# Indirect transfers without an index bound in a graph network kernel

## The chip, the cores and the metric

The kernel runs on one core of one Trainium2 chip. The time is the device time of one execution in microseconds; three runs of the kernel before are given by their median. The profile is of one further execution.

## The reference

The reference applies two graph layers to 10,000 nodes with 1024 features each. There are 12,500 edges (1250 random ones in both directions, and one from each node to itself), sorted by destination.

- The first layer is attention: RMS norm, a projection to 256, and two more projections `xl` and `xr`. Each edge's message is `xl[src] + xr[dst]`, its score a leaky ReLU times a weight vector in each of 4 heads. Scores are put through a softmax over each destination's edges, and the weighted sum of `xl[src]` is projected back to 1024. A layer norm of input plus result follows.
- The second is a network of three rounds on 256 features. In each, every node adds up its neighbours, `agg = segment_sum(h[src], dst)`, and `h` becomes `h + relu(layernorm(mlp(h + agg)))`. A projection in front, one behind, and layer norms surround it.

## The kernel before, in words

Nodes are padded to `ROWS` = 10,240, 80 tiles of 128 rows. Edges are put into 98 *items* of 128 slots each (`ITEMS_U`), 97 full and one with 84, since 97 x 128 + 84 = 12,500; 44 slots of the last item are padding. A *pair* is one item with one tile whose edges it holds; 176 pairs (`PAIRS`) in 44 *quads* of four cover all.

The kernel is a row of stages. Each opens a block in which every engine has its own program, and ends with a barrier of all engines. In order:

- `place_edges` (line 208) computes each edge's slot. It fills the tables of slots in HBM with blank values: `PAD_SRC` as node number for both the source and the destination of a padded slot, and -1 as row of a padded pair.
- `attention_inputs` (line 358) computes `xl` and `xr` for all nodes, a stage of matmuls. Beside it POOL scatters the edges into the tables: 100 times two indirect transfers with 125 indices each (line 634), waiting for all at the end.
- `attention_scores` (line 642) gathers, for each item, 128 rows of 1 KB of `xl` (line 746) and of `xr` (line 749). Buffers hold two batches of four items; from the third batch on POOL waits until VectorE has added up the batch two before (`message_done`). SyncE waits for each gather's semaphore and counts it in `ready` (line 724), for which VectorE's addition (line 840) waits. Scores, maxima per pair (`tops`, line 868) and the tables of maxima follow on TensorE, VectorE and ScalarE.
- `attention_sums` and `network_inputs` have no indirect transfer.
- Three times `add_neighbours` (line 1520) and `layer` (line 1646). In `add_neighbours` POOL gathers the 128 source rows of `h` for each of the 98 items (line 1565), up to 12 in flight (`RH`): it waits for `ready` of the item 12 before, which SyncE counts when a gather has landed (line 1553). TensorE waits once per quad, for the comparison masks of VectorE, for the quad's last item in `ready` and for the bank that ScalarE fills, and then multiplies mask by rows for four pairs (line 1586). ScalarE evacuates a tile when its last pair is done (line 1604).
- `network_outputs` (line 1870) has the last two projections and ends the kernel.

Every indirect transfer has `bounds_check` set to the last valid row of its table and `oob_is_err=False`: an index past the bound is skipped, and nothing is copied for it. A padded slot points to row `ROWS`, one past the last, so its 44 rows are skipped in the last gather of each sequence. The buffers of the last item are cleared beforehand (lines 732 and 1560).

Of the kernel before, what the change touches and what calls it, by code (L numbers as in the profile page):

```python
# [13 lines left out]
P = 128  # L14
# [18 lines left out]
ROWS = GROUPS * GROUP  # L33
# [14 lines left out]
ITEMS_U = -(-EDGES // P)  # L48
PAIRS = ITEMS_U + NARROW_TILES - 1
# [5 lines left out]
MAGIC = 12582912.0  # L55
BIG = float(2.0 ** 100)
FIRST_SEM = 160
PAD_SRC = ROWS


class Done:
# [75 lines left out]
class Stage:  # L137
# [6 lines left out]
    def sb(self, name, shape, dt=F32):  # L144
        return self.ctx.enter_context(self.nc.sbuf_tensor(f"{self.name}_{name}", shape, dt))
# [62 lines left out]
def place_edges(nc, env, src, dst, packed_dram, pointers_dram, item_tiles_dram, moves_dram):  # L208
# [3 lines left out]
    with ExitStack() as ctx:  # L212
# [60 lines left out]
        def _(pool):  # L273
# [10 lines left out]
            nc.gpsimd.memset(zeros[:], 0.0).then_inc(made, 1)  # L284
            nc.gpsimd.memset(no_edge[:], PAD_SRC).then_inc(made, 1)
            nc.gpsimd.memset(no_node[:], -1.0).then_inc(made, 1)
# [71 lines left out]
def attention_inputs(nc, env, x, W_down, Wl, Wr, rms_w, att, xl_dram, xr_dram, packed_dram, pointers_dram,  # L358
# [4 lines left out]
    with ExitStack() as ctx:  # L363
# [11 lines left out]
        moves = sb("moves_sb", [EP, EC, MOVE], I32)  # L375
# [28 lines left out]
        scattered = [stage.gpsimd_dma_sem(f"scattered{i}") for i in range(2)]  # L404
# [14 lines left out]
        @block.sync  # L419
        def _(sp):  # L420
            sp.dma_start(wd_whole[:], W_down.rearrange("(k p) n -> p k n", p=P)).then_inc(weights_in, 16)
            with nc.allow_non_contiguous_dma("a column of weights"):
                sp.dma_start(rw[:], rms_w.rearrange("(k p) -> p k", p=P)).then_inc(weights_in, 16)

            def load(p, u, j):
                t, s = p * 2 + j, u * 2 + j
                if inside(p - 2, T):
                    sp.wait_ge(xt_tp.sem, xt_tp.room(t))
                    sp.wait_ge(sq_done.sem, sq_done.room(t))
                if not isinstance(p, int) or tile_rows(t) == P:  # L430
                    sp.dma_start(x_buf[:, s, :], x[bass.ds(t * P, P), :]).then_inc(x_in[s], 16)
                else:

                    n = tile_rows(t)
                    if n:
                        sp.dma_start(x_buf[0:n, s, :], x[t * P:t * P + n, :]).then_inc(x_in[s], 16)
                    sp.dma_start(x_buf[n:P, s, :], x[0:P - n, :]).then_inc(x_in[s], 16)

            def step(p, u, q):
                load(p, u, 0)  # L440
                load(p, u, 1)
                if isinstance(p, int) and p == 0:
                    sp.dma_start(wlr_whole[:, :, 0:HID], Wl.rearrange("(k p) n -> p k n", p=P)).then_inc(weights_in, 16)
                    sp.dma_start(wlr_whole[:, :, HID:2 * HID], Wr.rearrange("(k p) n -> p k n", p=P)).then_inc(weights_in, 16)
                    sp.dma_start(att_b[:], att.rearrange("h d -> (h d)").partition_broadcast(P)).then_inc(weights_in, 16)
                    sp.dma_start(moves[:], moves_dram).then_inc(weights_in, 16)

            run(sp, T, 2, 0, step, last=2)
# [178 lines left out]

        @block.gpsimd
        def _(pool):
            last = [pool.to_reg(P * n - 1) for n in (ITEMS_U, PAIRS)]  # L630
            pool.wait_ge(weights_in, 96)
            for i in range(EC):
                for w, (table, row, a, b) in enumerate(((packed_dram, 0, 1, 3), (pointers_dram, 3, 4, 5))):
                    pool.indirect_dma_start(  # L634
                        out=table, out_offset=bass.IndirectOffsetOnAxis(ap=moves[:, i, row:row + 1], axis=0),
                        in_=moves[:, i, a:b], in_offset=None, bounds_check=last[w],
                        oob_is_err=False).then_inc(scattered[w], 16)
            for w in range(2):
                pool.wait_ge(scattered[w], EC * 16)


def attention_scores(nc, env, att, xl_dram, xr_dram, packed_dram, pointers_dram, item_tiles_dram):
# [4 lines left out]
    with ExitStack() as ctx:  # L647
# [35 lines left out]
        xl_in = [stage.gpsimd_dma_sem(f"xl_in{u}") for u in range(RB * BATCH)]  # L683
        xr_in = [stage.gpsimd_dma_sem(f"xr_in{u}") for u in range(RB * BATCH)]
# [18 lines left out]
        @block.sync  # L703
        def _(sp):
            sp.dma_start(env.packed[:], packed_dram.rearrange("(p k) c -> p k c", p=P)).then_inc(tables_in, 16)
            sp.dma_start(rows_k[:], pointers_dram.rearrange("(a r e) c -> r a (e c)", a=2, e=P)).then_inc(tables_in, 16)
            sp.dma_start(att_b[:], att.rearrange("h d -> (h d)").partition_broadcast(P)).then_inc(tables_in, 16)
            sp.dma_start(tile_b[:], item_tiles_dram[1, 0:PAIRS].partition_broadcast(P)).then_inc(tables_in, 16)

            def row(q):  # L710
                if q >= RP:
                    sp.wait_ge(away_done.sem, away_done.after(q - RP))
                sp.dma_start(prow[:, q % RP, :], pointers_dram[q * QUAD * P:(q + 1) * QUAD * P, 0].partition_broadcast(P)).then_inc(
                    prow_in[q % RP], 16)

            for q in range(RA):
                row(q)
            for b in range(BATCHES):
                row(b + RA)
                for i in range(b * BATCH, min(b * BATCH + BATCH, ITEMS_U)):  # L720
                    u, turn = i % (RB * BATCH), i // (RB * BATCH)
                    sp.wait_ge(xl_in[u], turn * 16 + 16)
                    sp.wait_ge(xr_in[u], turn * 16 + 16)
                    sp.sem_inc(ready, 1)
            for q in range(BATCHES + RA, QUADS):
                row(q)

        @block.gpsimd
        def _(pool):
            one = pool.to_reg(1.0)  # L730
            last_row = pool.to_reg(ROWS - 1)
            nc.gpsimd.memset(env.part[:, ITEMS_U - 1:BATCHES * BATCH, :], 0.0).then_inc(made, 1)
            nc.gpsimd.tensor_copy(identb[:], env.ident[:]).then_inc(made, 1)
            nc.gpsimd.memset(head_rows[:], 0.0).then_inc(made, 1)
            pool.wait_ge(made, 3)
            for n in range(PIECES):
                nc.gpsimd.affine_select(out=head_rows[:], in_=head_rows[:], compare_op=ALU.not_equal, fill=one, base=-n * HEADS,
                                        pattern=[[-1, HEADS], [0, P]], channel_multiplier=1).then_inc(made, 1)
                pool.wait_ge(made, 4 + n)
            nc.gpsimd.tensor_copy(head_ones[:], head_rows[:]).then_inc(made, 1)  # L740
            pool.wait_ge(tables_in, LOADS)
            for i in range(ITEMS_U):
                u, b = i % (RB * BATCH), i // BATCH
                if i % BATCH == 0 and b >= RB:
                    pool.wait_ge(message_done.sem, message_done.after(b - RB))
                pool.indirect_dma_start(out=env.part[:, i, 0:HID], out_offset=None, in_=xl_dram,
                                        in_offset=bass.IndirectOffsetOnAxis(ap=env.packed[:, i, 0:1], axis=0),
                                        bounds_check=last_row, oob_is_err=False).then_inc(xl_in[u], 16)
                pool.indirect_dma_start(out=xr[:, u, :], out_offset=None, in_=xr_dram,
                                        in_offset=bass.IndirectOffsetOnAxis(ap=env.packed[:, i, 1:2], axis=0),  # L750
                                        bounds_check=last_row, oob_is_err=False).then_inc(xr_in[u], 16)

        @block.tensor
        def _(pe):
# [765 lines left out]
def add_neighbours(nc, env, number, h_dram, weights, rows):  # L1520
# [3 lines left out]
    with ExitStack() as ctx:  # L1524
# [4 lines left out]
        RH = 12  # L1529
# [8 lines left out]
        h_in = [stage.gpsimd_dma_sem(f"h_in{u}") for u in range(RH)]  # L1538
# [16 lines left out]

        @block.gpsimd
        def _(pool):
            last_row = pool.to_reg(ROWS - 1)
            nc.gpsimd.memset(flat[:], 0.0).then_inc(flattened, 1)
            nc.gpsimd.memset(h_src[:, ITEMS_U - 1, :], 0.0).then_inc(cleared, 1)  # L1560
            pool.wait_ge(cleared, 1)
            for i in range(ITEMS_U):
                if i >= RH:
                    pool.wait_ge(ready, i - RH + 1)
                pool.indirect_dma_start(out=h_src[:, i, :], out_offset=None, in_=h_dram,  # L1565
                                        in_offset=bass.IndirectOffsetOnAxis(ap=env.packed[:, i, 0:1], axis=0),
                                        bounds_check=last_row, oob_is_err=False).then_inc(h_in[i % RH], 16)

        @block.tensor
        def _(pe):  # L1570
# [651 lines left out]
```

## Time and profile before

| what | us |
|---|---|
| median of 3 runs | 3621.36 (3619.99 to 3624.97) |
| the profiled execution's own time | 3619.13 |
| its span, first to last instruction | 3617.1 |
| TensorE busy with matmuls | 2975.2 (82%) |
| VectorE busy | 2131.0 (59%) |
| ScalarE busy | 1750.9 (48%) |
| POOL busy | 1475.3 (41%) |

The time of the profiled execution lies 2.0 us above its span. A busy share is an average over stages with different limits. What one stage needs is read from the waits and from the instructions in that stretch. An indirect transfer shows up twice: as a busy instruction of POOL (DMA_INDIRECT), and, later, as the landing of its data.

### The profile page before, as it was taken

How to read it: one execution, taken by the hardware profiler on the slowest of the kernel's cores; microseconds unless marked ns; L12 is line 12 of the kernel's file. 1: busy time of each engine (PE TensorE's matmuls, PEld its weight loads, DVE VectorE, ACT ScalarE, POOL GpSimd, SP SyncE). 2: the span in 40 equal slices, each digit the busy share in tenths (PEclk: the TensorE clock that was granted, in tenths of full speed). 3: DMA queues.
4: the chain of work that ended last, by engine and by line, in shares of the span. 5: the costliest groups of instructions: out<-in, count | busy, mean ns of one | idle time of the engine just before them, and what ended most of it. 6: DMA issues, size and time to landing. Idle time of an engine off the chain costs nothing. (4 is left out here: it accounts for less than half of the span.)

```text
span 3617.1 us, 58441 instructions
## 1 busy us (share of the span) xinstructions
PE 2975.2 (82%) x17260; PEld 2429.1 (67%) x17260; DVE 2131.0 (59%) x3865; ACT 1750.9 (48%) x3559; POOL 1475.3 (41%) x1529
## 2 busy tenths in 40 slices
PE   0899973447674899999999977976987895999998
PEld 0799961113353799999999955754655574888887
DVE  6566657776461555666665523742662475777777
ACT  0566640001142444444444444744654573777777
POOL 0777417660073222222222265357247432333333
PEclk9999985555587899999999999999999997999999
DMA  0555544331454333333333232443343243444443
GB/s 13 162 155 151 154 137 123 109 109 33 134 154 125 117 116 116 116 116 122 122 123 121 88 98 82 140 126 98 105 144 99 85 143 125 148 150 151 150 148 139
DMA packets 245996, 438.44 MB, mean 121 GB/s; under 512 B 36627, under 2 KB 165437, under 8 KB 245846
## 3 DMA queue, kind: packets, MB, share of 16 engines
q1 hardware_dynamic: 158966, 288.02, 25.1%
q0 software_dynamic: 29920, 64.42, 6.7%
q10 hardware_dynamic: 56960, 84.07, 6.3%
q8 instruction: 85, 1.39, 0.2%
q14 instruction: 65, 0.53, 0.1%
HBM read 279.34 MB, written 157.06 MB: 121 GB/s over the span
## 5 line engine op out<-in xcount | busy, mean ns | idle before, releaser
L1219 POOL TENSOR_TENSOR mid_x_buf<-mid_x_buf,mid_bd_b 128x256 f32<-128x256 f32 x320 | 238.3, 778 | 653.4 <-ACT mid_xn L1346 653.4
L1586 PE MATMUL sum_bank<-sum_h_src,sum_sel_l 128*128 x1056 | 272.7, 406 | 105.3 <-SPq L1553 69.6
L1983 POOL TENSOR_TENSOR post_x1o<-post_x1b,post_bb_b 128x1024 f32<-128x1024 f32 x80 | 192.2, 2404 | 379.6 <-DMA post_x1b<-x1b_rows 379.6
L1565 POOL DMA_INDIRECT sum_h_src<-h_rows,packed x294 | 303.2, 1031 | 89.5 <-issue 81.1
L1586 PEld LDWEIGHTS sum_bank<-sum_h_src,sum_sel_l 128*128 128x128 f32 x1056 | 199.1, 198 | 180.1 <-issue 155.8
L1803 POOL TENSOR_TENSOR layer_z<-layer_z,weights_nb_b 128x256 f32<-128x256 f32 x240 | 171.7, 748 | 340.5 <-DVE layer_z L1847 340.5
L1615 DVE TENSOR_TENSOR sum_sel_l<-iota_row,pointers 128x512 f32<-128x512 f32 x132 | 91.2, 695 | 307.5 <-PE sum_bank L1586 296.3
L1475 DVE TENSOR_TENSOR mid_hidT_lo<-mid_hid,mid_hidT_hi 128x256 fp32r<-128x256 f32 x160 | 89.2, 557 | 246.1 <-ACT mid_hidT_hi L1361 246.1
L1713 PE MATMUL layer_a_ps<-layer_zT,weights_wa 128*128 128x512 f32 x480 | 217.9, 597 | 1.3 <-DVE layer_aT_lo L1817 1.3
L577 DVE TENSOR_TENSOR pre_xT_lo<-pre_xT_ps,pre_xT_hi 128x1024 fp32r<-128x1024 f32 x80 | 98.0, 1225 | 162.7 <-ACT pre_xT_hi L512 162.7
L1164 PE MATMUL mid_w_ps<-mid_xnT_hi,mid_w_hi 128*128 128x256 f32 x1280 | 182.7, 286 | 1.3 <-DVE mid_xnT_lo L1439 0.9
L1604 ACT ACTIVATE rows<-sum_bank 128x256 f32<-128x256 f32 x237 | 90.7, 383 | 191.6 <-PE sum_bank L1586 189.6
L1164 PE MATMUL mid_w_ps<-mid_xnT_hi,mid_w_lo 128*128 128x256 f32 x1280 | 179.9, 284 | 0.0
L1164 PE MATMUL mid_w_ps<-mid_xnT_lo,mid_w_hi 128*128 128x256 f32 x1280 | 179.7, 283 | 0.0
L1928 PE MATMUL post_delta_ps<-post_wd_hi,post_dT_hi 128*128 128x512 f32 x640 | 171.8, 390 | 1.1 <-DVE post_x1o L2151 1.1
L1928 PE MATMUL post_delta_ps<-post_wd_hi,post_dT_lo 128*128 128x512 f32 x640 | 171.3, 390 | 0.0
L1928 PE MATMUL post_delta_ps<-post_wd_lo,post_dT_hi 128*128 128x512 f32 x640 | 171.2, 390 | 0.0
L634 POOL DMA_INDIRECT packed_slots<-pre_moves_sb x100 | 121.7, 1217 | 121.2 <-DMA pre_moves_sb<-moves 91.1
L872 DVE TENSOR_REDUCE scores_top<-scores_wide 128x8 f32<-128x1024 f32 x88 | 107.7, 1224 | 103.4 <-PE scores_wide L777 103.3
L1164 PEld LDWEIGHTS mid_w_ps<-mid_xnT_hi,mid_w_hi 128*128 128x128 f32 x1280 | 164.3, 191 | 2.0 <-DVE mid_xnT_lo L1439 1.4
L1164 PEld LDWEIGHTS mid_w_ps<-mid_xnT_hi,mid_w_lo 128*128 128x128 f32 x1280 | 165.2, 192 | 0.0
L1164 PEld LDWEIGHTS mid_w_ps<-mid_xnT_lo,mid_w_hi 128*128 128x128 f32 x1280 | 165.0, 192 | 0.0
(275 smaller groups left out, 7981.2 us busy)
## 6 DMA issues: line engine op xcount, KB each, us to landing
x1b_rows<-mid_x_buf ACTq DMA_DIRECT2D x80, 512.0 KB, 3.4
post_x1b<-x1b_rows SPq DMA_DIRECT2D x80, 512.0 KB, 3.4
pre_x_buf<-in_x_dram SPq DMA_DIRECT2D x79, 512.0 KB, 3.8
mid_x_buf<-in_x_dram SPq DMA_DIRECT2D x79, 512.0 KB, 4.0
out_dram<-post_x1o SPq DMA_DIRECT2D x78, 512.0 KB, 2.6
layer_h_row<-h_rows SPq DMA_DIRECT2D x60, 512.0 KB, 4.4
h_rows<-rows SPq DMA_DIRECT2D x60, 512.0 KB
scores_prow<-pair_pointers SPq DMA_DIRECT2D x44, 256.0 KB, 3.3
```

Source lines behind the costliest of these rows:

```text
L577: v.tensor_tensor(xT[1][:, u, :, j * P:(j + 1) * P], xT_ps[j][:], xT[0][:, u, :, j * P:(j + 1) * P].bitcast(F32), ALU.subtract).then_inc(x ...
L634: pool.indirect_dma_start(out=table, out_offset=bass.IndirectOffsetOnAxis(ap=moves[:, i, row:row + 1], axis=0), in_=moves[:, i, a:b], in_o ...
L872: v.tensor_reduce(top[:, k:k + 2, :].rearrange("p k h -> p (k h)"), wide[d][:].rearrange("p v h e -> p (v h) e"), AX.X, ALU.max).then_inc( ...
L1164: mm = nc.tensor.matmul(out, lhs(a, k), rhs(b, k), start=(a == b == 0 and k == 0), stop=(a == 1 and k == n_k - 1))
L1219: ins = nc.gpsimd.tensor_tensor(x_buf[:, s, n:n + HID], x_buf[:, s, n:n + HID], bd2_b[:, n:n + HID], ALU.add)
L1565: pool.indirect_dma_start(out=h_src[:, i, :], out_offset=None, in_=h_dram, in_offset=bass.IndirectOffsetOnAxis(ap=env.packed[:, i, 0:1], a ...
L1586: nc.tensor.matmul(bank[:, bass.ds(tile & (BANKS - 1), 1), 0:HID], sel[:, k // QUAD % R, u, :], h_src[:, bass.ds(item, 1), :], start=False ...
L1615: nc.vector.tensor_tensor(sel[:, b % R], env.iota_row[:, 0:P].unsqueeze(1).broadcast_to([P, QUAD, P]), pointers[:, b * QUAD:(b + 1) * QUAD ...
L1713: mm = nc.tensor.matmul(a_ps[m][:], wa[:, k, m * P:(m + 1) * P], zT[:, u % 2, k, :], start=(k == 0), stop=(k == KH - 1))
L1803: ins = nc.gpsimd.tensor_tensor(z[:, u, s, :], z[:, u, s, :], nb_b[:], ALU.add)
L1928: mm = nc.tensor.matmul(out, lhs(a, k), rhs(b, k), start=(a == b == 0 and k == 0), stop=(a == 1 and k == n_k - 1))
L1983: nc.gpsimd.tensor_tensor(x1o[:, r, :], x1b[:, u % RB, :], bb_b[:], ALU.add).then_inc(x1o_done.sem, 1)
```

## The change

The bound is left out of all five indirect transfers, with the registers that held it. Padded slots now point to row `ROWS - 1`, a padded node's row that exists in all three tables, so that the 44 padded rows are read where they were skipped. The rest of the kernel stays.

```diff
-PAD_SRC = ROWS
+PAD_SRC = ROWS - 1
...
-            last = [pool.to_reg(P * n - 1) for n in (ITEMS_U, PAIRS)]
...
-                        in_=moves[:, i, a:b], in_offset=None, bounds_check=last[w],
-                        oob_is_err=False).then_inc(scattered[w], 16)
+                        in_=moves[:, i, a:b], in_offset=None).then_inc(scattered[w], 16)
...
-            last_row = pool.to_reg(ROWS - 1)
...
-                                        in_offset=bass.IndirectOffsetOnAxis(ap=env.packed[:, i, 0:1], axis=0),
-                                        bounds_check=last_row, oob_is_err=False).then_inc(xl_in[u], 16)
+                                        in_offset=bass.IndirectOffsetOnAxis(ap=env.packed[:, i, 0:1], axis=0)).then_inc(xl_in[u], 16)
...
-                                        in_offset=bass.IndirectOffsetOnAxis(ap=env.packed[:, i, 1:2], axis=0),
-                                        bounds_check=last_row, oob_is_err=False).then_inc(xr_in[u], 16)
+                                        in_offset=bass.IndirectOffsetOnAxis(ap=env.packed[:, i, 1:2], axis=0)).then_inc(xr_in[u], 16)
...
-            last_row = pool.to_reg(ROWS - 1)
...
-                                        in_offset=bass.IndirectOffsetOnAxis(ap=env.packed[:, i, 0:1], axis=0),
-                                        bounds_check=last_row, oob_is_err=False).then_inc(h_in[i % RH], 16)
+                                        in_offset=bass.IndirectOffsetOnAxis(ap=env.packed[:, i, 0:1], axis=0)).then_inc(h_in[i % RH], 16)
```

## Rows read from the trace of the kernel before

**Rows 1.** Groups of instructions, POOL's indirect ones: busy us, mean ns, idle before.

```profile
L1565 POOL DMA_INDIRECT sum_h_src<-h_rows,packed x294 | 303.2, 1031 | 89.5 <-issue 81.1 <-SPq L1553 7.6 <-POOL sum_h_src L1560 0.8
L634 POOL DMA_INDIRECT packed_slots<-pre_moves_sb x100 | 121.7, 1217 | 121.2 <-DMA pre_moves_sb<-moves 91.1 <-issue 30.2
L634 POOL DMA_INDIRECT pair_pointers<-pre_moves_sb x100 | 121.4, 1214 | 37.7 <-issue 37.7
L749 POOL DMA_INDIRECT scores_xr<-xr_rows,packed x98 | 102.6, 1046 | 30.0 <-issue 30.0
L746 POOL DMA_INDIRECT part<-xl_rows,packed x98 | 100.5, 1026 | 50.4 <-issue 25.3 <-DVE scores_message L840 23.8 <-DMA scores_tile_b<-item_tiles 1.2
```

**Rows 2.** Single lines: ns min/median/max, first and last start; last row L1565's landing.

```profile
L634 POOL DMA_INDIRECT pair_pointers<-pre_moves_sb x100: 1185/1187/2027, 102.5 to 410.5; - x100
...
L749 POOL DMA_INDIRECT scores_xr<-xr_rows,packed x98: 992/998/1921, 531.1 to 811.0; - x98
...
L1565 POOL DMA_INDIRECT sum_h_src<-h_rows,packed x294: 994/998/1506, 2091.2 to 2836.0; - x147
...
DMA to landing us min/median/max: 2.7/2.8/5.6
```

**Rows 3.** Timeline of the first neighbour sum: start us, us, instruction, idle before.

```profile
2091.18 1.18 POOL L1565 DMA_INDIRECT sum_h_src<-h_rows,packed  x1 [0.28 <-POOL sum_h_src L1560]
2092.66 1.00 POOL L1565 DMA_INDIRECT sum_h_src<-h_rows,packed  x1 [0.30 <-issue]
...
2101.44 1.99 PE L1586 MATMUL sum_bank<-sum_h_src,sum_sel_l 128*128 x8 [1.11 <-ACT sum_bank L1593]
...
2103.79 1.99 PE L1586 MATMUL sum_bank<-sum_h_src,sum_sel_l 128*128 x8 [0.36 <-ACT sum_bank L1593]
...
2106.14 1.99 PE L1586 MATMUL sum_bank<-sum_h_src,sum_sel_l 128*128 x8 [0.36 <-SPq L1553]
...
2220.64 1.00 POOL L1565 DMA_INDIRECT sum_h_src<-h_rows,packed  x1 [0.30 <-issue]
...
2223.89 1.99 PE L1586 MATMUL sum_bank<-sum_h_src,sum_sel_l 128*128 x8 [0.54 <-SPq L1553]
...
2225.49 0.81 ACT L1604 ACTIVATE rows<-sum_bank 128x256 f32<-128x256 f32 x2 [0.48 <-PE sum_bank L1586]
```

**Rows 4.** Busy us in three stretches: PE, PEld, DVE, ACT, POOL, clock, DMA share, GB/s.

```profile
95.00:415.00 320.00, 309.58 (x2284) 293.57 (x2285) 193.44 (x356) 191.18 (x305) 243.13 (x200) 0.98 0.55 155
...
525.00:815.00 290.00, 109.66 (x532) 46.81 (x532) 197.34 (x285) 18.39 (x62) 206.33 (x203) 0.50 0.41 120
...
2101.44:2220.00 118.56, 87.72 (x334) 65.07 (x335) 28.59 (x41) 56.94 (x150) 91.42 (x90) 0.94 0.35 99
```

**Rows 5.** Timeline of the score stage, two additions of a batch.

```profile
647.26 1.26 DVE L840 TENSOR_TENSOR scores_message<-part,scores_xr 128x1024 f32<-128x1024 f32 x1 [0.21 <-DVE scores_parts L864]
...
659.38 1.22 DVE L840 TENSOR_TENSOR scores_message<-part,scores_xr 128x1024 f32<-128x1024 f32 x1 [0.21 <-DVE scores_parts L864]
```

**Rows 6.** Line L840, VectorE's addition: durations, starts; its idle before it (us, times).

```profile
L840 DVE TENSOR_TENSOR scores_message<-part,scores_xr x25: 1224/1226/1265, 543.0 to 829.8; 128x1024 f32<-128x1024 f32 x25
...
  SPq L724: 9.7, 4
  DVE scores_parts L864: 4.5, 21
```

**Rows 7.** Waits: who waited for whom, us in total, times, longest us.

```profile
POOL part L732 <- POOLq L162: 112.4, 1, 112.4
...
PE sum_bank L1586 <- SPq L1553: 69.6, 59, 2.7
...
POOL part L746 <- DVE scores_message L840: 23.8, 14, 1.8
```

**Rows 8.** DMA, 2090 to 2228 us (queue 0), then 2222 to 2228 (all).

```profile
q0 software_dynamic: 4704, 12.81, 32.4%
...
DMA packets 48, 0.09 MB, mean 14 GB/s; under 512 B 27, under 2 KB 27, under 8 KB 48
```

## The prediction

> **What bounds the kernel now.** I read the page first for the share of each engine, then the groups of POOL instructions, because every edited instruction is one of POOL's indirect transfers. There are 690 of them, in five groups [rows 1]: 200 scatters of edge indices (L634), 196 gathers for the attention scores (L746, L749) and 294 gathers in the three neighbour sums (L1565). Together they keep POOL busy for 121.7 + 121.4 + 102.6 + 100.5 + 303.2 = 749.4 us, a fifth of the span. So the questions are what one of them costs without the bound, and where POOL is late. The stages are separated by barriers of all engines, so each stage is judged by what ends last in it; the chain of waits on the page shows only the last stage, in which there is no indirect transfer.
>
> Next, the durations of one instruction. They are almost constant: gathers take 998 ns in the median, 992 to 994 at the least, and scatters 1187 ns [rows 2]. Between two of them lie 0.30 us (2092.66) [rows 3], so gathers start every 1.30 us.
>
> Then where that pace shows:
>
> - *The scatters* lie in a stage in which TensorE is busy for 309.58 of 320 us [rows 4]. The last one starts at 410.5 us [rows 2], and POOL then sits idle for 112.4 us until the next stage's first instruction [rows 7]. Nothing waits for them earlier.
> - *The score stage.* POOL works there for 206.33 of 290 us [rows 4], yet it is not the last one waited for. One batch has 8 gathers, 8 x 1.30 = 10.4 us, and the additions of two batches start at 647.26 and 659.38, 12.12 us apart [rows 5]. VectorE's idle time ahead of that addition is 9.7 us, 4 times, where gathers had to land, and 4.5 us over the other 21, where its own previous instruction was last [rows 6]; POOL in turn waited 23.8 us in 14 places for VectorE to free a buffer [rows 7]. So gathers are late only while the stage fills.
> - *The neighbour sums.* Here they do set the pace. In the first of the three, gathers start from 2091.18 to 2220.64 [rows 3], 129.46 us for 97 steps, 1.335 each (some take up to 1.5 us), and TensorE's last group of matmuls starts 3.25 us after the last gather, released by SyncE's report that it landed (2223.89) [rows 3]. Over the three stages TensorE sat idle for 69.6 us, 59 times, for that report [rows 7].
>
> **The change part by part.**
>
> *The registers.* Five registers that hold bounds are no longer loaded, one or two per stage. No instruction of theirs is counted in POOL's groups. Between the clearing memset and the first gather of a sum stage lie 0.28 us in all (2091.18) [rows 3]; that is the most one could take, below 1.4 us for five, and part of it is the wait for the memset. I take 0.
>
> *The descriptors' work.* This is the term that decides, and the trace has no unbounded transfer. What it has is the last gather of each sum stage: 44 of its 128 indices (97 x 128 + 84 = 12500 edges) lie past the bound today. It takes 1.00 us (2220.64) [rows 3], like the others whose indices are all inside. So nothing is saved or paid on the chip when the comparison comes out the other way. It still issues packets for the skipped rows: 48 packets, of which 27 are under 512 B, and 0.09 MB [rows 8]; a whole sum stage has 4704 packets [rows 8], 48 for each of 98 gathers as well. 16 of a gather's 48 are then the increments of its semaphore, and 27 - 16 = 11 = 44 / 4 are shrunken data packets. A skipped row is thus written as an empty one, by the same steps. That looks like a selection per row, not like a branch, and says that the comparison is a small part of 998 ns. It doesn't say whether it goes when no bound is given.
> Ends of the range for one gather: at best the whole 1.00 us goes and only the gap of 0.30 stays; at worst it takes what the other indirect form takes, 1.19 us, so +0.19. Between these I take the nearest row, that of the gather whose outcome differs and whose time does not: 0 change.
>
> *What a change per gather would be worth.* In a sum stage 98 gathers stand on the path: 98 x d, three times, 294 x d. The gain has a floor. Where gathers are early, TensorE's groups of 8 matmuls start 2.35 us apart (2103.79, 2106.14) [rows 3]. 44 groups from 2101.44 would end at 2101.44 + 44 x 2.35 = 2204.8, plus 0.9 us for the last eviction, against 2226.3 now (2225.49 + 0.81) [rows 3]. So a stage can gain some 20.6 us and three 62 us, reached when a gather is 0.2 us shorter. The idle time of 69.6 us is an upper bound from another side. In the score stage the two batches that fill it pay 16 x d, at most the 9.7 us; a longer gather has 12.12 - 10.4 = 1.7 us of slack per batch, 0.2 us each. The scatters give and cost nothing until 200 of them have used 112.4 us, +0.56 us each; if that cover went, each would cost 200 x d.
>
> *The padded rows.* They are now read: 44 rows of 1 KB more in the last gather of each of the five sequences. In the sums that one is on the path. A whole stage's gathers bring 12.81 MB at some 99 GB/s in the stretch of the sums [rows 8, 4]; 45 KB at that rate are 0.45 us. If alone on the engines it may go faster: the last gather lands some 3 us after its start like the others although it shrank by a third. I take 0.3 us, three times, 0.9 us. In the score stage the last gather starts at 811.0 [rows 2] and its batch is added at 829.8 [rows 6], 16 us after it has landed: 0. The products get zeros times finite rows instead of zeros times zeros, in the same instructions.
>
> **Sum.** 0 + 0 + 0.9 us on the profiled execution of 3619.13 us (span 3617.1 us, 2.0 us around it) gives 3620.0. The median of the runs is 3621.36, 2.2 us above that execution, so I forecast 3622.2, rounded to 3622.
>
> *A page weighed.* The row above says that descriptors are the pace: back-to-back instructions of 1.00 us with POOL hardly waiting [rows 1, 3]. The Trainium skill, "DMA: Bandwidth & Descriptors", section "Anatomy of one DMA — SWDGE (gpsimd) path", puts nearly all of a fixed cost of about 2 us into the completion and calls descriptor generation small, so that many descriptors can be emitted before it shows. By that rule even the fastest generation would bring 0 us here. The trace disagrees for this kernel, where landing takes 2.8 us but 12 gathers may be in flight, so that their latency is hidden and the pace of generation is not. By the row a shorter generation is worth 294 us per us.
>
> **The rivals.**
>
> *Generation gets shorter.* The comparison and selection stand in each row's work, 998 / 128 = 7.8 ns per row; one or two steps less of a short sequence would be some per cent. For: the instruction names no bound, and nothing else in it changes. Against: the constant 1.00 us of the gather with skipped rows. As its price I take half of the 0.19 us between the two indirect forms, 0.1 us: 294 x 0.1 + 16 x 0.1 = 31 us, so 3591. The threshold of 7.2 us is reached from 0.025 us; the floor gives 3622 - 62 - 9 = 3551.
>
> *The instruction is the same.* The bound is carried by a register's value, and without one the same steps may run against the largest value. This gives the forecast too, 3622, and is counted with it; what would show it is a median of exactly 998 ns again.
>
> *Generation gets longer,* because the form without a bound takes other steps. Nearest row 1.19 us: 294 x 0.19 + 16 x 0.19 = 59 us, 3681. The slack of 0.2 us per gather just holds in the score stage. Nothing in the trace speaks for it but that the forms differ at all.
>
> *The padded rows are slow: on the other side.* All 44 name one row of 1 KB, the last, so that all 16 engines read one place at once, right where a sum stage ends. Gathers usually land 2.8 us after issue; the worst of the 294 took 5.6 [rows 2]. At that price each sum stage ends 2.8 us later, 8.4 in all, 3630.5. It decides from 2.4 us per stage. For: the place is on the path. Against: 44 KB are little beside the 128 KB that one gather brings without delay.
>
> **How the numbers follow.** Forecast (and the same instruction): 0.47. Shorter generation: 0.37. Longer generation: 0.08. Slow padded rows: 0.08. No change can be told here from one within 0.2%, 7.2 us. So faster 0.37, same 0.47, slower 0.16. The likeliest case's own range is 3617 to 3628. For 8 in 10 the range has to take in most of the shorter generation, to 0.14 us per gather, 3622 - 43 = 3579, about 3580, and the slow padded rows, so 3634 above.
>
> **What would show it.** Right: L1565, L746 and L749 at 998 ns and L634 near 1188; three sum stages as long as before, within 1 us; TensorE's wait on L1553 near 70 us; queue 0's volume in a sum stage up from 12.81 to 12.85 MB with 4704 packets. Wrong: another median of L1565, with 294 times the difference in the time down to the floor; or the same median with the last matmul group over 2.4 us later behind the last gather. If scatters alone changed, the time should not.

## The result and the profile after

The changed kernel takes 3603.28 us in the median (3601.47 to 3603.52), the kernel before 3623.39 us beside it on the same chip (3619.99 to 3625.75). The ratio is 0.9942, with an interval of 0.9929 to 0.9956: some 20 us, more than can be no change. The forecast was 3622 with no change; its range, 3580 to 3634, held the time. The profiled executions differ by 16.7 us (spans of 3617.1 and 3600.4 us).

First the groups of POOL's indirect instructions in the profile after (busy us, mean ns, idle time before). They answer to [rows 1]:

```profile
L1559 POOL DMA_INDIRECT sum_h_src<-h_rows,packed x294 | 281.8, 958 | 89.4 <-issue 85.9 <-SPq L1548 2.7 <-POOL sum_h_src L1554 0.8
L633 POOL DMA_INDIRECT packed_slots<-pre_moves_sb x100 | 121.4, 1214 | 122.1 <-DMA pre_moves_sb<-moves 91.9 <-issue 30.2
L633 POOL DMA_INDIRECT pair_pointers<-pre_moves_sb x100 | 120.9, 1209 | 37.7 <-issue 37.7
L745 POOL DMA_INDIRECT scores_xr<-xr_rows,packed x98 | 103.0, 1051 | 30.0 <-issue 30.0
...
L743 POOL DMA_INDIRECT part<-xl_rows,packed x98 | 98.2, 1002 | 54.9 <-DVE scores_message L835 28.5 <-issue 25.3 <-DMA scores_tile_b<-item_tiles 1.1
```

The sums' gathers are busy for 281.8 us where they were for 303.2. The scatters did not change. The gathers of the score stage hardly did in their sum, although each names no bound either. The single lines (ns, least, median, most, then first and last start) say why one must not stop at the mean; they answer to [rows 2]:

```profile
L633 POOL DMA_INDIRECT pair_pointers<-pre_moves_sb x100: 1182/1187/2029, 103.4 to 410.7; - x100
...
L743 POOL DMA_INDIRECT part<-xl_rows,packed x98: 940/946/1894, 531.2 to 814.1; - x98
...
L745 POOL DMA_INDIRECT scores_xr<-xr_rows,packed x98: 942/946/1997, 532.6 to 815.3; - x98
...
L1559 POOL DMA_INDIRECT sum_h_src<-h_rows,packed x294: 942/946/1465, 2097.1 to 2821.0; - x147
```

Every gather's median fell by the same 52 ns, from 998 to 946. In the score stage single gathers grew: the mean of L745 is 1051 ns, above its median by more than before. The last gather of that stage starts at 815.3 us, later than the 811.0 of [rows 2].

The tail of the first sum (start us, us, instruction, idle before), to be laid beside [rows 3]:

```profile
2220.31 0.95 POOL L1559 DMA_INDIRECT sum_h_src<-h_rows,packed  x1 [0.30 <-issue]
...
2223.76 1.99 PE L1579 MATMUL sum_bank<-sum_h_src,sum_sel_l 128*128 x8 [0.68 <-SPq L1548]
...
2225.35 0.81 ACT L1597 ACTIVATE rows<-sum_bank 128x256 f32<-128x256 f32 x2 [0.48 <-PE sum_bank L1579]
```

The gap of 0.30 us stayed. The last matmul group starts 3.45 us after the last gather (3.25 before); it now waits for 44 more rows. The waits after, beside [rows 7] (who waited for whom: us in total, times, longest):

```profile
POOL part L729 <- POOLq L162: 114.1, 1, 114.1
...
PE sum_bank L1579 <- SPq L1548: 56.5, 53, 2.9
```

TensorE's wait for landed gathers fell by 13.1 us, from 69.6 to 56.5: more than half of the sums' gain came out of the wait that the prediction named. The matmuls of the same line were busy for 6.6 us less (272.7 before, 266.1 after), which no run here explains. The DMA view after (2090 to 2228 us, queue 0, then 2221.5 to 2227 us, all), beside [rows 8]:

```profile
q0 software_dynamic: 4704, 12.85, 32.0%
...
DMA packets 48, 0.13 MB, mean 24 GB/s; under 512 B 16, under 2 KB 16, under 8 KB 48
```

The last gather still has 48 packets, but the 11 small ones for skipped rows are gone: 16 are under 512 B, its semaphore's. The padded rows are read.

Where the time lies, by stage, from the starts in the traces (us; a sum stage is counted from its first memset to the next stage's first VectorE instruction, the score stage from POOL's copy of the identity to its clearing of `attsum_flat`):

```
                                   before   after   difference
stages up to the scores             525.0   526.6      +1.6
score stage                         415.9   418.7      +2.8
three neighbour sums                422.0   400.5     -21.5
  of which strings of 98 gathers    388.9   367.5     -21.4
```

The other stages differ by 1.6 us or less each. So the sums gained more than 294 x 0.052 = 15.3 us, and the score stage became slower although nearly all of its gathers are shorter. Each needed an explanation.

### The profile page after: what moved, and what is told of

Read it like the earlier page. It is cut to its first block and busy times, and to the rows that moved or that the text cites. A ratio compares the mean times of both kernels' runs of the same rounds, so it can differ in the third digit from the quotient of the medians.

```text
span 3600.4 us, 58435 instructions
## 1 busy us (share of the span) xinstructions
PE 2969.6 (82%) x17260; PEld 2422.6 (67%) x17260; DVE 2133.5 (59%) x3865; ACT 1750.6 (49%) x3559; POOL 1450.7 (40%) x1529
## 5 line engine op out<-in xcount | busy, mean ns | idle before, releaser
L1579 PE MATMUL sum_bank<-sum_h_src,sum_sel_l 128*128 x1056 | 266.1, 397 | 92.0 <-SPq L1548 56.5
L1559 POOL DMA_INDIRECT sum_h_src<-h_rows,packed x294 | 281.8, 958 | 89.4 <-issue 85.9
L633 POOL DMA_INDIRECT packed_slots<-pre_moves_sb x100 | 121.4, 1214 | 122.1 <-DMA pre_moves_sb<-moves 91.9
```

Source lines behind the costliest of these rows:

```text
L633: pool.indirect_dma_start(out=table, out_offset=bass.IndirectOffsetOnAxis(ap=moves[:, i, row:row + 1], axis=0), in_=moves[:, i, a:b], in_o ...
L1579: nc.tensor.matmul(bank[:, bass.ds(tile & (BANKS - 1), 1), 0:HID], sel[:, k // QUAD % R, u, :], h_src[:, bass.ds(item, 1), :], start=False ...
```

## Experiments

All of them are variants of these two kernels; a line of their traces is named by its own number. Theory: each gather is 52 ns shorter without a bound, and the rest of the differences comes from the moments at which POOL and VectorE meet. Rivals: the padding (fewer skipped rows), the scatters, or the placement of the program as a whole.

### The padding and the scatters alone, then the sums, then the scores

```
-PAD_SRC = ROWS
+PAD_SRC = ROWS - 1
...
-                        in_=moves[:, i, a:b], in_offset=None, bounds_check=last[w],
-                        oob_is_err=False).then_inc(scattered[w], 16)
+                        in_=moves[:, i, a:b], in_offset=None).then_inc(scattered[w], 16)
```

> Padded edges point to the last padded row and the scatters have no bound, but all gathers keep theirs. Theory A (the bound costs 52 ns in each gather's generation, and that paces the neighbour sums): gathers stay at a median of 998 ns, first sum stage near 140.5 us from its first memset to the next stage's first VectorE instruction, time within 0.1% of before (3623 us in the median, +-4). Rival B (the gain comes from the padded rows being read instead of skipped, or from the scatters): near 3603 us with sum stages near 133 us. The scatters stay at 1187 ns under both.

Measured: 3621.73 beside 3621.31 us, ratio 1.0004 (0.9995 to 1.0013). The sums' gathers have a median of 1002 ns and the scatters, now without a bound, one of 1190 ns. Both are 3 to 4 ns above the kernel before, so medians scatter by that much between executions. The stages are as before but for the third sum, 143.3 us. Padding and unbounded scatters show no effect on the time.

The same with the sums unbounded as well:

```
-            last_row = pool.to_reg(ROWS - 1)
...
-                                        in_offset=bass.IndirectOffsetOnAxis(ap=env.packed[:, i, 0:1], axis=0),
-                                        bounds_check=last_row, oob_is_err=False).then_inc(h_in[i % RH], 16)
+                                        in_offset=bass.IndirectOffsetOnAxis(ap=env.packed[:, i, 0:1], axis=0)).then_inc(h_in[i % RH], 16)
```

> As e1, and the gathers of the three neighbour sums have no bound; those of the score stage keep theirs. Theory A with its second part (in the score stage shorter gathers fall on VectorE's second cast of each batch and lengthen it, which costs about 3 us): gathers of the sums 946 ns, of the scores 998 ns, the cast at 174 ns, score stage 416 us, sum stages 133 to 134 us, time 21 to 24 us below before, so 0 to 4 us below the changed kernel. Rival (the score stage's 2.8 us are scatter between executions): equal to the changed kernel, with either stage length at random.

Measured: 3599.32 beside 3621.31 us, ratio 0.994 (0.9926 to 0.9954). Its single lines:

```profile
L747 POOL DMA_INDIRECT scores_xr<-xr_rows,packed x98: 994/998/1921, 531.5 to 811.0; - x98
...
L1562 POOL DMA_INDIRECT sum_h_src<-h_rows,packed x294: 942/946/1465, 2092.2 to 2818.8; - x147
```

The bounded gathers stayed at 998 ns and the unbounded ones went to 946 in one and the same program, so it is the bound of the instruction and not the placement. The score stage took 415.3 us, as with bounds, and the sums 403.5. The whole gain is in the sums.

The other half: padding changed, and of the instructions only the two gathers of the score stage without a bound (the same edit at `xl_in` and `xr_in`).

> Only the score stage's gathers lose the bound (padded edges point to the last padded row). Theory A: gathers there 946 ns, sums at 998 ns and 140.6 us each, score stage 418 to 419 us, VectorE's second cast at about 360 ns in the median, time 1 to 5 us above before. Rival (shorter gathers help a little while the stage fills, nothing else): 0 to 2 us below before.

Measured: 3625.01 beside 3621.31 us, ratio 1.0007 (0.9998 to 1.0016). The whole time can't be told from no change, but the stage can be read: 418.5 us against 415.9 before, with `scores_xr` at a median of 949 ns. The bound removed from these 196 gathers buys nothing and costs that stage 2.6 us. What costs it is a single small VectorE instruction, the second cast of a batch. In the kernel before (duration ns, least, median, most):

```profile
L860 DVE CAST scores_parts<-scores_rest x25: 174/174/176, 548.7 to 842.1; 128x16 bf16<-128x16 f32 x25
```

and in this experiment:

```profile
L857 DVE CAST scores_parts<-scores_rest x25: 174/364/369, 548.3 to 845.7; 128x16 bf16<-128x16 f32 x25
```

In the changed kernel it is the same, 361 ns in the median and 332 in the mean, against 175 before. VectorE sets that stage's pace [rows 6]. 25 casts that last 0.16 us longer are 3.9 us, of which the stage shows 2.8.

The scatter of the stages without any change is needed to read these numbers:

> The kernel before once more, for a second trace: how far stage lengths scatter between two executions. If they scatter by under 1 us, the score stage's 415.9 us of before against 418.7 us of the changed kernel is an effect; if by 3 us or more, it is none.

Measured: 3620.27 and 3618.04 us for the same kernel; score stage 416.3, sums 142.5, 140.0 and 141.4, casts 174 ns, TensorE's wait 68.5 us. Single sum stages scatter by up to 3.7 us: 140.0 to 143.7 us in the four traces with all masks and bounded sums, 133.1 to 136.5 in the five without bounds. The score stage scatters less. In the seven traces in which its gathers have a bound it took 415.2 to 416.3 us, in the six in which they have none and the cast is long, 418.2 to 419.1. So its loss is no scatter, though it is small beside that of the whole time.

### What lengthens the cast

In the kernel after (start us, us, instruction), the sixth and the eighth of a batch's 8 gathers, and the cast:

```profile
656.52 1.22 DVE L842 SCALAR_TENSOR_TENSOR scores_message<-scores_message 128x1024 f32<-128x1024 f32 x1
657.13 1.43 POOL L745 DMA_INDIRECT scores_xr<-xr_rows,packed  x1 [0.30 <-issue]
...
660.12 0.95 POOL L745 DMA_INDIRECT scores_xr<-xr_rows,packed  x1 [0.30 <-issue]
...
660.70 0.36 DVE L855 CAST scores_parts<-scores_rest 128x16 bf16<-128x16 f32 x1
```

The same in the kernel before:

```profile
654.39 1.22 DVE L847 SCALAR_TENSOR_TENSOR scores_message<-scores_message 128x1024 f32<-128x1024 f32 x1
655.30 1.18 POOL L749 DMA_INDIRECT scores_xr<-xr_rows,packed  x1 [0.30 <-issue]
...
658.09 1.00 POOL L749 DMA_INDIRECT scores_xr<-xr_rows,packed  x1 [0.30 <-issue]
...
658.57 0.17 DVE L860 CAST scores_parts<-scores_rest 128x16 bf16<-128x16 f32 x1
```

After, the cast starts 0.58 us into a gather and ends at 661.06, when the gather does (661.07). Before, it starts 0.48 us into it and takes 0.17 us. Over all traces, 175 of these second casts start 0.31 to 0.49 us into a gather and take 174 to 176 ns, and 133 start at 0.54 to 0.59 us and end with the gather, within 0.01 us. The offset has moved because the sixth gather is itself held by a VectorE instruction, L842 after and L847 before. It ends 0.82 us after that one without a bound and 0.87 us with it (from 654.39 + 1.22 to 655.30 + 1.18), and the seventh is 0.05 us shorter. So the eighth comes 0.1 us earlier against VectorE. To test this I moved the grid of gathers back by an idle memset of POOL's.

```
+        pause = sb("pause", [P, BATCHES, 80])
...
+                    nc.gpsimd.memset(pause[:, b, :], 0.0)    # ahead of a batch's gathers
```

> The changed kernel with one memset of 128x80 on POOL (about 0.16 us) ahead of each batch's gathers in the score stage, where POOL waits for VectorE anyway. If the lengthened cast is a matter of when a gather falls on it, all gathers shift by about 0.2 us: the cast goes back to 174 ns, the stage to 415 to 416 us, the time to 3 us below the changed kernel. If shorter gathers slow VectorE whatever their phase, the cast stays near 360 ns and the time that of the changed kernel or 0 to 2 us more.

Measured: 3603.36 beside 3621.31 us; cast still 359 ns in the median, stage 418.5 us. The expectation failed. In the changed kernel VectorE's L842, which works on two inputs, holds one gather in 20 of the 25 batches, the sixth in 12 of them; that one ends 0.82 us after L842, whenever it started. In the run with the memset the sixth gather of the same batch started 0.73 us after VectorE's instruction instead of 0.61 and lasted 1.30 us instead of 1.43. So what is put ahead of it is swallowed there. The memset belongs behind it, ahead of the eighth:

```
+                if i % BATCH == BATCH - 1:
+                    nc.gpsimd.memset(pause[:, b, :], 0.0)
```

> The changed kernel with the memset of 128x80 ahead of the eighth gather of every batch of the score stage, so behind the gather that VectorE holds up. In the run with the memset ahead of the first gather the held gather took up the shift: it ended 0.82 us after VectorE's instruction as before, and the cast began 0.58 us into the eighth gather again. Theory: the cast is held only if it begins beyond some 0.5 us of a gather; the eighth gather now starts 0.15 to 0.25 us later, the cast begins 0.35 to 0.45 us into it and takes 174 ns, the stage goes from 419 to 415 us, the time to 3599 us, 3 to 4 below the changed kernel. Rival (any gather beside the cast holds it): cast at 400 ns or more, time 3603 to 3606 us.

Measured: 3605.47 beside 3622.04 us. It moved too little: the memset's 0.18 us lay nearly all in the gap of 0.30 us, and the gather came 0.05 us later. In 14 batches the cast began 0.54 or 0.55 us into it; it took 408 ns in the median. A failed shift again, with the moment still inside the held part. With 224 elements instead of 80 the memset takes 0.30 us:

> As e7_shifted_late with a memset of 128x224, about 0.28 us. The one of 128x80 took 0.18 us and moved the eighth gather by only 0.05, since the rest fell into the gap of 0.30 us between two gathers; the cast began 0.54 us into the gather and was still held. Now the gather should move by about 0.15 us, the cast begin 0.43 us into it. In all traces so far casts that began up to 0.49 us into a gather took 174 ns and those from 0.53 to 0.59 us took until its end. If the moment decides, the cast takes 174 ns, the score stage 414 to 416 us, the time is 3598 to 3601 us against 3621 to 3623 of before. If the held cast follows from shorter gathers whatever the moment, cast near 500 ns, time 3605 us or more.

Measured: 3604.13 beside 3622.35 us, ratio 0.9952 (0.9939 to 0.9966). The cast's line, then the timeline:

```profile
L858 DVE CAST scores_parts<-scores_rest x25: 174/174/369, 548.9 to 844.9; 128x16 bf16<-128x16 f32 x25
```

```profile
660.27 0.30 POOL L747 MEMSET scores_pause<- 128x224 f32 x1
660.73 0.95 POOL L748 DMA_INDIRECT scores_xr<-xr_rows,packed  x1 [0.16 <-issue]
...
661.18 0.18 DVE L858 CAST scores_parts<-scores_rest 128x16 bf16<-128x16 f32 x1
```

Now the cast starts 0.45 us into the gather, of the same length as before, and takes 0.18 us. So it is in 14 batches of this execution. In 7 others the cast still starts 0.58 or 0.59 us into the gather and takes 359 to 369 ns. The same instructions with gathers of the same length come out either way, so the moment decides. The stage took 417.3 us, 1.4 less than after; the 414 to 416 us that were expected were not reached. Seven casts are still held, and in the 14 shifted batches the first cast, which now starts with the gather, takes 196 to 205 ns instead of 174. The program as a whole was not faster than the changed kernel; its first sum, untouched by the edit, happened to be long (136.5 us).

The timeline shows VectorE and POOL holding each other in both directions: the gather L745 for the 0.61 us that L842 had left, the cast for the 0.37 us that the gather had left. The Trainium skill, "SBUF — State Buffer", section "Who interferes with whom", says that a VectorE instruction with two SBUF inputs and a GpSimd instruction that reads SBUF contend, that casts may use the shared port pair too, and that whichever was issued first blocks the other fully. Where VectorE came first the trace agrees: the gather is held for VectorE's rest. Where the gather came first it agrees in part only: a cast is held if it starts late in the gather and not if it starts early, so a gather does not block it from its start on. A VectorE instruction with two SBUF inputs isn't held by a running gather at all, as the comparison masks of the sums show: before, 97 of them start 0.03 us or more into a gather, and each takes 0.69 us as without one.

### Why the sums gained more than 15.3 us

A held gather exists in the sums too. Before (start us, us, instruction):

```profile
2139.02 0.69 DVE L1615 TENSOR_TENSOR sum_sel_l<-iota_row,pointers 128x512 f32<-128x512 f32 x1 [4.29 <-PE sum_bank L1586]
2139.08 1.50 POOL L1565 DMA_INDIRECT sum_h_src<-h_rows,packed  x1 [0.30 <-issue]
...
2140.88 0.99 POOL L1565 DMA_INDIRECT sum_h_src<-h_rows,packed  x1 [0.30 <-SPq L1553]
...
2141.38 0.69 DVE L1615 TENSOR_TENSOR sum_sel_l<-iota_row,pointers 128x512 f32<-128x512 f32 x1 [1.67 <-PE sum_bank L1586]
```

The first mask ends at 2139.71 and the gather at 2140.58, 0.87 us later. The second mask starts 0.50 us into a gather, and neither of the two is longer than usual. Every lengthened gather of the sums but the first of a stage (1.12 to 1.18 us), before and after, began while a mask ran, and ended 0.87 or 0.88 us after it (0.82 without a bound). These are the "up to 1.5 us" that the prediction saw and gave no cause. To see the bound's share by itself, both forms were run with all masks but the first three quads' left out (a tiny memset in their place; so the sums are computed from old masks):

```
+                    nc.vector.memset(speck[:, b:b + 1], 0.0).then_inc(sel_done.sem, 1)
+                    continue
```

> With bounds, but VectorE makes only the first three quads' comparison masks of each neighbour sum and sets a single column to zero in place of each later one, so that the sums are other ones. Theory: a gather that starts while VectorE works on a mask (0.69 us) is held until it ends, which lengthened some 10 of 98 gathers by 0.3 us each. Expected: no gather of the sums beyond 1.1 us except in the first few, 98 gathers in 126.5 us from first to last start (97 x 1.30 and a little) in place of 129.5 to 129.8. Rival (the long ones come from transfers' descriptors waiting for room): about 10 long ones per stage again, 129.5 us.

> The changed kernel with VectorE making only the first three quads' masks of each neighbour sum (one column set to zero in place of each later one, so the sums are other ones). Against e5_quiet_bounded (98 gathers in 126.5 us from first to last start): with no gather held, 97 x 1.252 = 121.4 us, 5.1 us less, the bound's own share of a sum stage. The 6.0 to 7.7 us measured with masks would then be 5.1 plus fewer or shorter held gathers. If this pair differs by 6 us or more, the bound's own price was underrated.

Measured: 3609.7 and 3595.84 us (one execution each). Their gathers, with bounds:

```profile
L1566 POOL DMA_INDIRECT sum_h_src<-h_rows,packed x294: 994/998/1180, 2091.6 to 2826.8; - x147
```

and without:

```profile
L1560 POOL DMA_INDIRECT sum_h_src<-h_rows,packed x294: 942/946/1182, 2094.5 to 2813.7; - x147
```

Nothing over 1.19 us is left, and the strings of 98 gathers are 126.54, 126.48 and 126.47 us against 121.53, 121.46 and 121.42: 5.0 us each, which is 97 x 0.052. With the masks in place the strings differ by 6.2, 7.7 and 7.4 us. So about 5 us per stage are the bound's, and the other 1 to 3 us are held gathers. Before, 9, 10 and 11 gathers per stage were held (over 15 ns longer than the median, the stage's first left out), for 2.9 to 3.4 us; after, 4, 3 and 2, for 0.7 to 1.7 us. Over 12 such stages of kernels with bounded sums and 15 of unbounded ones the means are 3.8 us (2.5 to 5.9) and 1.6 us (0.7 to 3.9), 2.2 us per stage. Why the shorter grid is hit less often isn't settled. I have shown the hit, not what sets its frequency.

### Of what the bound's price consists

Gathers of 125, 96 and 64 indices in the three sums, and scatters of 112 instead of 125, with bounds and without (rows past these counts are left out of the sums and tables):

```
+            n = (125, 96, 64)[number]
...
-                pool.indirect_dma_start(out=h_src[:, i, :], out_offset=None, in_=h_dram,
+                pool.indirect_dma_start(out=h_src[0:n, i, :], out_offset=None, in_=h_dram,
```

> With bounds everywhere: the three sums gather 125, 96 and 64 rows of an item in place of 128, the scatters move 112 of 125 edges (rows and edges left out make the output another one); padded edges point to the last padded row. With e4_sizes_unbounded this gives the price of a bound by the number of indices and by the form. If the price is one of each index (52 ns / 128 = 0.41 ns), the two kernels' gathers differ by 51, 39 and 26 ns. If it is one of the instruction, by 52 ns each. If it hangs on the count being a multiple of 16, 0 at 125. The scatters took 1187 ns with and without a bound at 125 indices: at 112 they differ by about 45 ns if the count was the reason, by 0 if the form was.

> The same sizes without bounds (125, 96 and 64 rows gathered, 112 of 125 edges scattered; output another one). Expected against e4_sizes_bounded: by index -51, -39, -26 ns; by instruction -52 each; if multiples of 16 alone have the price, 0 at 125, and -45 ns for the scatters of 112.

Measured, medians in ns (the 128 from the kernels before and after):

```
indices            128    125     96     64    scatter 125   scatter 112
with bound         998   1273    964    947       1187           942
without            946   1209    920    908       1187           942
difference          52     64     44     39          0             0
```

Neither expected pattern came, the one by index (51, 39 and 26 ns) nor the one by instruction (52 each). The three counts that are multiples of 16 roughly fit a price of some 26 ns per instruction and 0.2 ns per index, (52 - 39) / 64, so about half and half at 128; the 64 ns at 125 lie off that line. A scatter pays nothing for a bound that skips. And the scatters' 1187 ns, which the prediction took for the cost of another form, was their count of 125: at 112 they take 942 ns, and a gather of 125 takes 1273. Of the counts tried, 125 is the only one that isn't a multiple of 16; whether that is the reason was not tried on another count.

Last, bounds kept, with out-of-range indices told as an error instead of skipped (there are none, as the padding is changed too):

```
-                                        bounds_check=last_row, oob_is_err=False).then_inc(h_in[i % RH], 16)
+                                        bounds_check=last_row, oob_is_err=True).then_inc(h_in[i % RH], 16)
```

> Bounds in all transfers as before, padded edges at the last padded row, and an index past the bound is an error in place of a skip (none is past it). If the 52 ns of a gather are the comparison itself, its median is 998 ns again. If they belong to the skipping of rows, it is 946 ns, or something between.

Measured: 3627.58 us (one execution), and

```profile
L634 POOL DMA_INDIRECT pair_pointers<-pre_moves_sb x100: 1210/1214/2033, 103.8 to 420.6; - x100
...
L1565 POOL DMA_INDIRECT sum_h_src<-h_rows,packed x294: 1007/1012/1525, 2092.0 to 2844.8; - x147
```

An error flag costs 14 ns more than a skip in a gather and 27 in a scatter. So it is not the skipping as such that the 52 ns pay for; a bound in either form costs a gather more than none. Which work of the instruction goes with the bound stays open.

## Why the prediction was wrong, by its steps

- *What bounds the sums* was right. Their length followed the gathers' pace one for one: the strings lost 21.4 us, the stages 21.5.
- *The registers,* 0: nothing of them is to be seen. In the first experiment they are gone for the scatters alone and the time is the same.
- *The descriptors' work* is the step that failed. It was taken as 0 change per gather and measured -0.052 us. The row it rested on, 1.00 us for the gather with 44 skipped rows, was read rightly: the outcome of the comparison costs nothing that shows. But that says nothing of what it costs to have one, as the prediction noted itself before it chose 0 by "the nearest row". The rival, generation gets shorter, was what happened, at half the price given (0.1 us): with 0.052 its own formula gives 294 x 0.052 + 16 x 0.052 = 16.1 us.
- *The other end,* +0.19 us, rested on a misreading. The 1187 ns of the scatters was put down to the other form of transfer and goes with the count of 125 indices.
- *The scatters* give nothing: right, but not only because of the 112.4 us behind them; they have no price to lose. Behind them POOL still waits 114.1 us.
- *The score stage,* 16 x d and else nothing: wrong in sign. It lost 2.8 us, because a VectorE instruction on the path came to lie in the late part of a gather. The prediction asked only whether gathers would be late, not whom they hold.
- *The padded rows,* 0.3 us per sum: right in size in the first two sums, 3.45 - 3.25 = 0.2 us and 3.36 - 3.23 = 0.1 us. In the third the last matmul group starts 4.9 us after the last gather (3.3 before), but the group ahead of it was already released late, at 2823.57, for gathers that hold no padded row; why they landed late isn't shown. That the padded rows are slow (2.8 us) did not happen. The packets, 12.85 MB and 48 to the last gather, came as written.
- *The floor* of 2.35 us per quad was not reached: TensorE still waits 56.5 us.
- *The Trainium skill weighed,* "DMA: Bandwidth & Descriptors", section "Anatomy of one DMA — SWDGE (gpsimd) path": by its rule, as the prediction applied it, a faster generation brings 0, by the row 294 us per us. The row's side held: 0.052 us became 15 of the 21.5 us.

The difference adds up as -15.3 (the bound in 294 gathers), some -6 (fewer and shorter held gathers, why fewer is open), +2.8 (score stage), 0 (scatters, registers), together -18.5. The two profiled executions differ by 16.7, with +1.6 us in the stages ahead of the scores, which the change doesn't touch but for the scatters, and the medians by 20.1; the stages' own scatter, up to 3.7 us in a sum stage, covers the rest. The chosen number was one of three that the trace couldn't tell apart; 0.37 went to the one that came.

The version with bounds kept in the score stage and dropped in the sums has the lower median, 3599.32 us, 22.0 below the kernel before beside it. It gets the gain and not the held cast. Its interval overlaps the changed kernel's (0.9926 to 0.9954 beside 0.9929 to 0.9956); that it is better is shown in the score stage (415.3 against 418.7 us), not in the whole.

## What to carry to other kernels

Where a pace is set by one kind of instruction, its price per instruction times their number is the whole case: if the trace lacks the new form, a row in which only the data differ doesn't bound it, and the forecast should lean to neither side. Before a number of another form is used as a bound, compare its sizes too, here 125 against 128 indices. And when an instruction on POOL is made shorter, look at which VectorE instructions start during it: a stage bound by VectorE may get slower.

## What the runs showed of the hardware

- A bound costs a gather 52 ns at 128 indices (998 against 946) and 39 at 64 (947 against 908). A scatter pays 0 for a bound that skips (1187 ns at 125 indices, 942 at 112, with and without), and 27 ns more if the bound is told as an error (1214).
- A count of 125 is dearer than 128: gathers 1273 against 998 ns; scatters 1187 against 942 at 112.
- A gather that starts while VectorE works on two inputs lasts until 0.82 us (0.87 with a bound) after that ends. The other way round, VectorE's masks with two inputs take 0.69 us wherever they start from 0.03 us on in a gather.
- A cast of 174 ns, the second of a batch, is held to the gather's end if it starts 0.54 to 0.59 us into it, and not at 0.31 to 0.49 us. Six of the third casts, at 0.72 to 0.78 us, took 196 to 235 ns, to within 0.03 us of the gather's end.
- A memset of 0.18 us between two gathers delays the second by only 0.05 us; most of it fits into the gap of 0.30 us.
